# Spreading the weight sums of a quantized feed-forward layer over its pieces, with contiguous weight pieces

## The diff under test

- The weight sums are spread: VectorE makes one gate/up sum after each of the pieces 2 to 5 of six, GpSimd one down sum after each of the first four pieces of the next six, behind that piece's store and the load it issues; the drains between GpSimd's sums become waits on a semaphore.
- In the summing iterations ScalarE's queue issues the loads of the pieces, not GpSimd's.
- The host lays out Wqkv, w_gate and w_up so that each piece is contiguous in HBM; the Wqkv tile on the chip follows. GpSimd issues three Wqkv loads, not one, before the first layer-norm statistics.
- The quantized gate and up weights of every `c` have a solid tile of their own (before, `c` = 1 to 3 shared a strided one).
- The down ring has six buffers of 2048 columns instead of three of 4096 (28 loads a pair, not 14).
- `DN_FILL` moves four down matmuls from unit 3 to unit 2 and begins one product earlier there. On VectorE `add_out(j, 0)` moves to unit 2, behind `s2_sum`; for the first pair `ln_stats(3)`, `act_quant(3)` and `x_sums(1)` move. The transposes of h all come ahead of the output loads.

```diff
-DN_FILL = ((0, 0, 0, 0, 0, 0, 0), (0, 6, 4, 6, 4, 6, 6), (0, 0, 0, 6, 8, 8, 8), (8, 7, 7, 7, 7, 7, 7))
+DN_FILL = ((0, 0, 0, 0, 0, 0, 0), (0, 6, 4, 6, 4, 6, 6), (0, 0, 5, 7, 7, 7, 8), (6, 6, 6, 7, 7, 7, 7))
...
-    wqkvT_h = nc.dram_tensor("wqkvT", [D, 3 * D], F32, kind="ExternalInput").ap()
+    wqkvT_h = nc.dram_tensor("wqkvT", [6, 128, 4096], F32, kind="ExternalInput").ap()
...
-    wgT_h = nc.dram_tensor("wgT", [D, FI], F32, kind="ExternalInput").ap()
+    wgT_h = nc.dram_tensor("wgT", [4, D, 1024], F32, kind="ExternalInput").ap()
...
-        ring = [at(f"ring{i}", [128, 4096], FP8, (42 + 4 * i) * KB) for i in range(3)]
+        ROFF = (46, 48, 50, 52, 142, 209)
+        ring = [at(f"ring{i}", [128, 2048], FP8, ROFF[i] * KB) for i in range(6)]
...
             def quant_store(p):
...
                 if p + 2 < NQ:
                     stage_load(NQ + p + 2)
-                if r == 3:
-                    g.wait_ge(SM["v_tq"], i + 1)
-                    for c in range(2):
-                        g.dma_start(out=wgu_h[2 * qd + c, :, 3:7, m, :], ...).then_inc(SM["s_tq"], 16)
-                if r == 5:
-                    down_sums(i)
-                    g.wait_ge(SM["g_td"], i + 1)
-                    g.dma_start(out=wdn_h[3:7, :, i, :]...).then_inc(SM["s_tqd"], 16)
+                if i >= 1:
+                    down_sum(i - 1, r)
+                if p == NQ - 1:
+                    for r in range(5):
+                        down_sum(i, r)
...
-                g.tensor_tensor(t1, b12, b11, ALU.subtract, saturate=False)
-                g.tensor_tensor(t3, b22, b12, ALU.subtract, saturate=False)
-                g.drain()
-                g.tensor_tensor(t2, b22, t1, ALU.subtract, saturate=False)
-                g.drain()
-                g.tensor_tensor(nt4, b21, t2, ALU.subtract, saturate=False).then_inc(SM["g_td"], 1)
+                if step == 0:
+                    gate_up_store(i)
+                    if i >= 1:
+                        g.wait_ge(SM["s_tqd"], 16 * i)
+                    g.tensor_tensor(t1, b12, b11, ALU.subtract, saturate=False).then_inc(SM["g_ts"], 1)
+                if step == 1:
+                    g.tensor_tensor(t3, b22, b12, ALU.subtract, saturate=False).then_inc(SM["g_ts"], 1)
+                if step == 2:
+                    g.wait_ge(SM["g_ts"], 4 * i + 1)
+                    g.tensor_tensor(t2, b22, t1, ALU.subtract, saturate=False).then_inc(SM["g_ts"], 1)
...
+            def gate_up_store(i):
+                m, qd = i % 4, i // 4
+                g.wait_ge(SM["v_tq"], 4 * i + 4)
+                for c in range(2):
+                    g.dma_start(out=wgu_h[2 * qd + c, :, 3:7, m, :], ...).then_inc(SM["s_tq"], 16)
...
-            load_wqkv(0)
+            for j in range(3):
+                load_wqkv(j)
...
+            def stage_next(n):
+                sc.wait_ge(SM["a_abs"], n - 1)
+                sc.dma_start(out=stage[n % 2][:], in_=quant_src(n % NQ)).then_inc(SM[f"s_sta{n % 2}"], 16)
...
             def quantize(p):
...
-                if p % 6 == 3:
-                    weight_sums(p // 6)
+                weight_sum(p // 6, p % 6)
+            def weight_sum(i, r):
...
+                if r == 2:
+                    if i >= 1:
+                        v.wait_ge(SM["s_tq"], 32 * i)
+                    TT(t1, g1, u1, ALU.subtract, saturate=False).then_inc(SM["v_tq"], 1)
+                if r == 3:
+                    TT(t3, g2, g1, ALU.subtract, saturate=False).then_inc(SM["v_tq"], 1)
...
                 if u == 2 and p >= 1:
                     s2_sum(j)
+                    add_out(j, 0)
...
                 if u == 1 and p >= 1:
-                    add_out(j, 0)
                     s1_sum(j)
```

More of the change, by code:

```diff
@@ L92, in quant_src @@
             m, qd = i % 4 + 4 * (r // 2), i // 4
-            return (wuT_h, wgT_h)[r % 2][m * 128:(m + 1) * 128, qd * 1024:(qd + 1) * 1024]
+            return (wuT_h, wgT_h)[r % 2][qd, m * 128:(m + 1) * 128, :]
         k = i + 16 * (r - 4)
@@ L130, in build_nc @@
             *[f"s_xl{s}" for s in range(NSUB)], *[f"s_xr{s}" for s in range(NSUB)], *[f"s_xo{s}" for s in range(NSUB)],
-            "s_stg0", "s_stg1", *[f"s_qo{i}" for i in range(8)], "s_tq", "s_tqd",
-            *[f"s_wc{c}" for c in range(8)], *[f"s_rw{i}" for i in range(3)],
+            "s_stg0", "s_stg1", "s_sta0", "s_sta1", *[f"s_qo{i}" for i in range(8)], "s_tq", "s_tqd",
+            *[f"s_wc{c}" for c in range(8)], *[f"s_rw{i}" for i in range(6)],
             "s_xb", "s_rl0", "s_rl1", "s_out0", "s_out1",
@@ L179, in build_nc @@
         lns = at("lns", [128, 64], F32, 216 * KB + 896)
-        wstrip = at("wstrip", [128, 7 * 6144], FP8, 0)
-        wsolid = {c: at(f"wsolid{c}", [128, 7 * 2048], FP8, o * KB) for c, o in ((0, 151), (4, 82), (5, 68), (6, 54), (7, 100))}
-        ring = [at(f"ring{i}", [128, 4096], FP8, (42 + 4 * i) * KB) for i in range(3)]
+        COFF = (151, 0, 16, 32, 82, 68, 54, 100)
+        wgu = [at(f"wgu{c}", [128, 7 * 2048], FP8, COFF[c] * KB) for c in range(8)]
+        ROFF = (46, 48, 50, 52, 142, 209)
+        ring = [at(f"ring{i}", [128, 2048], FP8, ROFF[i] * KB) for i in range(6)]
         xnb = at("xnb", [128, D], F32, 96 * KB)
@@ L190, in build_nc @@
         m16 = [[at(f"mh{u}_{b}", [128, D], F16, MOFF[u][b] * KB) for b in range(2)] for u in range(4)]
-        xk1 = [at(f"xk1_{i}", [128, D], F16, (144, 142)[i] * KB) for i in range(2)]
-        xk0 = [at(f"xk0_{i}", [128, D], F16, (146, 209)[i] * KB) for i in range(2)]
+        xk1 = [at(f"xk1_{i}", [128, D], F16, (144, 14)[i] * KB) for i in range(2)]
+        xk0 = [at(f"xk0_{i}", [128, D], F16, (146, 30)[i] * KB) for i in range(2)]
         xS = [at(f"xS_{i}", [128, 1536], F16, (148, 211)[i] * KB) for i in range(2)]
@@ L208, in gu_weight @@
         def gu_weight(c, o):
-            if 1 <= c <= 3:
-                return wstrip[:, o * 6144 + (c - 1) * 2048:o * 6144 + c * 2048]
-            return wsolid[c][:, o * 2048:(o + 1) * 2048]
+            return wgu[c][:, o * 2048:(o + 1) * 2048]
         def xq_row(k):
@@ L298, in load_gu @@
                     sync.wait_ge(SM["t_qkv"], 24 * (nt - 1) + 8 * c)
[L299 to L302, removed]
+                sync.dma_start(out=wgu[c][:], in_=wgu_h[c].rearrange("p o m f -> p (o m f)")).then_inc(SM[f"s_wc{c}"], 16)
             load_ln(0, 0)
@@ L362, in sync_body @@
                 if p >= 1:
-                    for i in range(1, 4):
+                    for i in range(1, 8):
                         hq_transpose(p - 1, i)
@@ L366, in sync_body @@
                     load_out(p - 1, 1)
-                    for i in range(4, 8):
-                        hq_transpose(p - 1, i)
                 for k in (2 * p + 2, 2 * p + 3):
@@ new lines, in down_sum @@
+                if step == 1:
[3 more added lines that the diff above has]
+                    g.tensor_tensor(t2, b22, t1, ALU.subtract, saturate=False).then_inc(SM["g_ts"], 1)
+                if step == 3:
+                    g.wait_ge(SM["g_ts"], 4 * i + 3)
+                    g.tensor_tensor(nt4, b21, t2, ALU.subtract, saturate=False).then_inc(SM["g_ts"], 1)
@@ new lines, in down_sum @@
+                if step == 4:
+                    g.wait_ge(SM["g_ts"], 4 * i + 4)
+                    g.dma_start(out=wdn_h[3:7, :, i, :].rearrange("o p f -> p o f"),
+                                in_=tqd[:].rearrange("p (o f) -> p o f", o=4)).then_inc(SM["s_tqd"], 16)
+            def gate_up_store(i):
+                m, qd = i % 4, i // 4
+                g.wait_ge(SM["v_tq"], 4 * i + 4)
+                for c in range(2):
+                    g.dma_start(out=wgu_h[2 * qd + c, :, 3:7, m, :],
+                                in_=tq[:].rearrange("p (o c f) -> p c o f", o=4, c=2)[:, c, :, :]
+                                ).then_inc(SM["s_tq"], 16)
@@ L425, in load_wqkv @@
             def load_wqkv(j):
-                g.dma_start(out=wqkv[:].rearrange("p (m f) -> p m f", m=8)[:, :, j * 512:(j + 1) * 512],
-                            in_=wqkvT_h.rearrange("(m p) f -> p m f", p=128)[:, :, j * 512:(j + 1) * 512]
-                            ).then_inc(SM[f"s_wq{j}"], 16)
+                g.dma_start(out=wqkv[:, j * 4096:(j + 1) * 4096], in_=wqkvT_h[j]).then_inc(SM[f"s_wq{j}"], 16)
             def rstd(t):
@@ L441, in gpsimd_body @@
             g.drain()
-            load_wqkv(0)
+            for j in range(3):
+                load_wqkv(j)
             for s in range(NSUB):
                 rstd_first(s)
-            for j in range(1, 6):
-                if j == 5 and nt > 1:
-                    rstd(1)
+            for j in range(3, 6):
                 load_wqkv(j)
@@ L453, in gpsimd_body @@
                 g.dma_start(out=c_bias[row:row + 1, :], in_=bproj_h).then_inc(SM["s_bias"], 16)
+            if nt > 1:
+                rstd(1)
             stage_load(0)
@@ L463, in gpsimd_body @@
                 for c in range(24):
[L464 to L467, removed]
```

(95 more changed lines are left out.)

25 lines of the change are left out of this document (8 added, 17 removed).

## What the kernel has to compute

```python
def _L0_attn_ref(x, Wqkv, Wproj, bproj):          # 1024 wide, 16 heads
    qkv = jnp.einsum('bnm,fm->bnf', x, Wqkv).reshape(b, n, N_HEADS, -1)
    q, k, v = ...
    attn = jax.nn.softmax(jnp.einsum('bnhd,bngd->bnhg', q, k) / SCALE, axis=-1)
    out = jnp.einsum('bnhg,bngd->bnhd', attn, v).reshape(b, n, -1)
    return jnp.einsum('bni,mi->bnm', out, Wproj) + bproj

def _weight_quant(w):                             # values -1, 0, 1
    scale = 1.0 / jnp.clip(jnp.mean(jnp.abs(w)), 1e-05)
    return jnp.clip(jnp.round(w * scale), -1.0, 1.0) / scale
def _act_quant(x):                                # 8 bits, by row
    scale = 127.0 / jnp.clip(jnp.max(jnp.abs(x), axis=-1, keepdims=True), 1e-05)
    return jnp.clip(jnp.round(x * scale), -128.0, 127.0) / scale
def _bitlinear(x, w):
    return jnp.einsum('bsi,oi->bso', _act_quant(x), _weight_quant(w))
def _L0_ffn_ref(x, w_gate, w_up, w_down):         # 1024 -> 4096 -> 1024
    return _bitlinear(silu(_bitlinear(x, w_gate)) * _bitlinear(x, w_up), w_down)

x = x + _L0_attn_ref(_layernorm(x), Wqkv, Wproj, bproj)
x = x + _L0_ffn_ref(_layernorm(x), w_gate, w_up, w_down)
```

## Baseline

| | before |
|---|---|
| median of 3 runs | 3842.06 us (3836.8 to 3844.47) |
| profiled execution, its own time | 3843.28 us |
| span of its slowest core | 3841.7 us |
| spans of the 8 cores | 3784.3 to 3841.7 us |

### One profiled run, no edit

The page is one execution under the profiler, slowest core; times in us unless marked ns, Lnnn a source line. Parts: engine busy times, 40 slices in busy tenths (PEclk is TensorE's granted clock), DMA queues, the critical chain, the costliest instruction groups (busy, mean ns, idle before and its releaser), DMA issues.

```text
span 3841.7 us, 89088 instructions; the slowest of 8 cores (3784.3 to 3841.7 us)
## 1 busy us (share of the span) xinstructions
PE 3534.2 (92%) x34498; PEld 1960.8 (51%) x34498; DVE 2661.2 (69%) x3545; ACT 1509.2 (39%) x1922; POOL 914.3 (24%) x1186
## 2 busy tenths in 40 slices
PE   6999897888898778999999999999999999999996
PEld 5776675666666643444444444344444444444442
DVE  2443346777777657878778777778878787777773
ACT  2555552332232233443343344334434333433441
POOL 1111112333333202322222232223223222322322
PEclk9999998999899899999999999999999999999998
DMA  9767765555565665776777667767767767777766
GB/s 190 192 184 193 197 187 152 159 159 166 164 183 160 180 207 116 178 181 172 173 190 170 180 181 177 153 178 180 175 181 178 177 172 178 179 175 179 177 174 170
DMA packets 504670, 674.03 MB, mean 175 GB/s; under 512 B 356992, under 2 KB 363392, under 8 KB 503552
## 3 DMA queue, kind: packets, MB, share of 16 engines
q0 software_dynamic: 106928, 366.01, 35.6%
q1 hardware_dynamic: 397328, 302.32, 32.7%
HBM read 501.49 MB, written 89.13 MB: 154 GB/s over the span
## 4 chain that ended last, share of the span: by engine, by line
PE 66%; DMA 13%; DVE 6%; issue 5%; DVEq 4%; POOL 2%; SPq 2%; ACT 1%; POOLq 1%; ACTq 0%
PE pp L681 34%; PE pp L704 17%; PE pp L550 9%; DMA ring<-wdn_scr 5%; PE pp L629 3%; DMA dA<-mh 2%; DMA stage<-wgT 2%; DVE q L1018 2%; DMA stage<-wuT 1%; SPq L269 1%; DVEq L1017 1%; DMA xk<-xnb 1%; PE pp L552 1%; PE pp L532 1%; DMA wqkv_sb<-wqkvT 1%
## 5 line engine op out<-in xcount | busy, mean ns | idle before, releaser
L704 PE MATMUL pp<-ring,dA 128*128 128x512 fp8e4 x3584 | 874.8, 381 | 77.7 <-DMA ring<-wdn_scr 40.0
L550 PE MATMUL pp<-xn_fm,wqkv_sb 128*64 128x256 bf16 x6144 | 767.1, 281 | 34.5 <-issue 18.5
L552 PE MATMUL pp<-xn_fm,wqkv_sb 128*64 128x256 bf16 x6144 | 768.0, 282 | 14.3 <-issue 14.3
L550 PEld LDWEIGHTS pp<-xn_fm,wqkv_sb 128*64 128x64 bf16 x6144 | 665.1, 113 | 95.4 <-issue 68.3
L552 PEld LDWEIGHTS pp<-xn_fm,wqkv_sb 128*64 128x64 bf16 x6144 | 664.9, 113 | 15.2 <-issue 15.0
L681 PE MATMUL pp<-wsolid,xk 128*128 128x512 fp8e4 x2560 | 615.5, 382 | 7.0 <-DMA wsolid<-wgu_scr 4.8
L704 PEld LDWEIGHTS pp<-ring,dA 128*128 128x128 f16 x3584 | 348.6, 98 | 519.8 <-issue 114.7
L482 POOL DMA_DIRECT2D ring<-wdn_scr x448 | 249.6, 557 | 1456.8 <-PE pp L704 1334.4
L681 PE MATMUL pp<-wsolid,xS 128*128 128x512 fp8e4 x1920 | 457.7, 380 | 12.4 <-DVE T L1092 12.4
L681 PEld LDWEIGHTS pp<-wsolid,xk 128*128 128x128 f16 x2560 | 251.5, 98 | 314.0 <-issue 17.0
L1117 DVE SCALAR_TENSOR_TENSOR m<-T,agm,T 128x1024 f32<-128x1024 f32 x256 | 350.0, 1367 | 33.3 <-issue 9.0
(11 more groups left out here) (108 smaller groups left out, 3848.9 us busy)
## 6 DMA issues: line engine op xcount, KB each, us to landing
ring<-wdn_scr POOLq DMA_DIRECT2D x448, 512.0 KB, 5.0
x_ln<-x SPq DMA_DIRECT2D x64, 512.0 KB, 8.5
stage<-wuT POOLq DMA_DIRECT2D x64, 512.0 KB, 6.0
stage<-wgT POOLq DMA_DIRECT2D x64, 512.0 KB, 6.6
x_res<-x SPq DMA_DIRECT2D x64, 512.0 KB, 12.0
stage<-wdT POOLq DMA_DIRECT2D x64, 512.0 KB, 4.7
xnew_scr<-x_res SPq DMA_DIRECT2D x64, 512.0 KB, 6.6
xnb<-xnew_scr SPq DMA_DIRECT2D x64, 512.0 KB, 4.6
```

The lines of the kernel that those rows point to most:

```text
L550: t.matmul(bank[0:64, hh * 256:(hh + 1) * 256], w, xf[:, m * 512:m * 512 + 256], start=(m == 0), stop=(m == 7))
L552: ins = t.matmul(bank[64:128, hh * 256:(hh + 1) * 256], w, xf[:, m * 512 + 256:(m + 1) * 512], start=(m == 0), stop=(m == 7))
L704: ins = t.matmul(P[4 + i % 2][:], rows[i][:, m * 128:(m + 1) * 128], ring[w % 3][:, (m % 8) * 512:(m % 8 + 1) * 512], start=(m == 0 and i ...
```

## Expected

Quantizing iterations were taken as paced by the store-load-wait loop, the feed-forward stage by a TensorE full but for ring waits. 45 + 20 - 12 + 5 = 58 us off 3842 gave 3784 us, within 3748 to 3826.

## On the chip

New time over old: 0.9843, so faster.

The changed kernel takes 3783.5 us (median of 4 runs); the ratio to the kernel before is 0.9843, with a 95% interval of 0.9806 to 0.9879, some 60 us faster. The prediction was 3784 us.

The account below looks back on a forecast made before the run.

Parts of the forecast that it names:

- The quantizing loop: Attention's nine quantizing iterations: GpSimd stores a piece, issues the next load, VectorE waits; moving sums out of the way returns 45 us.
- The floor under the quantizing iterations: Quantizing iterations take 89 us each, summing ones 80; the difference over nine, about 82 us, is the most that can return.
- The summing iterations: Attention's summing iterations: the loads that ScalarE now issues are off the path, so 0 us.
- The ring: Feed-forward stage: TensorE is full but for 40.0 us of ring waits; six half pieces allow finer refilling, 20 us back.
- The early second sum: Feed-forward unit 2: five matmuls need the second sum of dA and first output addition one product earlier; 12 us lost.
- its way to a slower kernel: Early sum and its addition hold TensorE 2.5 us in each of 31 pairs, ring gives nothing: 3870 us; slower 0.07.
- The contiguous Wqkv pieces: Wqkv loads: contiguous pieces return 5 of 12.9 us of waits.

## Looking back

### Why the prediction was right in its total, and wrong in its terms

The kernel became 60 us faster because its quantizing iterations became 82 us shorter (756 to 675 us) and its summing iterations 28 us (469 to 442 us), while the start lost 13 us and the feed-forward stage 33 us. Two causes carry the gain: the weight sums no longer stand in one go ahead of the next load (42 us of the quantizing iterations), and the gate and up weights lie in HBM so that each piece is contiguous (30 us of the quantizing iterations and 26 of the summing ones). The forecast of 58 us met the total by luck: its terms erred in opposite directions.

The runs told here each undo one part in a kernel that copies x and h where the changed kernel transposes them by DMA; without the transposition its output is not the layer's, and its attention stretches are within 8 us of the changed kernel's.

- **The quantizing loop, mechanism right, mis-sized: 45 us forecast, 82 measured.** The prediction saw GpSimd's block of four sums stand ahead of the next store and load, and VectorE wait for the piece. TensorE's waits behind the copies of xn_fm, in which it saw that loop, fell from 45.7 us (43.0 of them in these iterations) to 3.0. With the sums of both engines put back into one go the stretch grew by 42 us, so the spread as a whole gave nearly what was forecast. But GpSimd's block is not all of it: put back alone it cost the kernel 22 us, where both engines' sums together cost 35. What the prediction left out is the layout: with the gate and up weights strided in HBM again, the stretch was 30 us longer than in a run of the contiguous layout on the same chip. The two make 72 of the 82 us, if they add up, which no run with both undone shows; the rest is not attributed.
- **The floor under the quantizing iterations was none.** The prediction took the pace of the summing iterations, 80 us each, as the best that the quantizing ones could reach. After the change these run at 79 us each (675 us over the 8.58 iterations that the prediction counts), and the summing ones at 75. Some 21 of the 82 us are the matmuls' own time, 638 us before at a granted clock of 0.94 in the stretch and 617 us after at 0.98. With the sums in one go the clock fell again, to 0.95. No run separates the clock from the waits.
- **The summing iterations, forecast as 0, gave 28 us.** The prediction looked only at who issues the loads, and there it was right: with GpSimd issuing them again the stretch did not grow (446 and 439 us). The step that failed is that it took the contiguous pieces for neutral. With the strided layout alone put back the stretch is 469 us, 26 us over a run of the contiguous layout on the same chip. On core 2 of these two runs a gate piece then lands 5.5 us after its issue instead of 4.3, and ScalarE waits 17 us for pieces instead of 5. That its copies of the qkv products, which TensorE needs, wait behind is argued from the order on ScalarE's queue; no row shows it. The Trainium skill ("DMA: Bandwidth & Descriptors", section "Latency and other measured facts") lists copies that slow down when the rows of a tile start at certain large powers of two apart in HBM, and advises to pad that distance or to lay tiles out contiguously. The runs here agree in direction with rows of 4 KB that start 16 KB apart, which is far below the distances listed there; why it is so no run shows.
- **The ring, forecast as 20 us back, gave little.** TensorE's waits for the ring were 33 us before and 27 after (medians of the cores, from 1420 us on; on the slowest core of each 36.1 and 36.8 in the body of the stage). The prediction took them for a matter of the buffers' size. With the transposes replaced by copies they fell to 5 us, so what they wait out goes mostly with the transposes' traffic, and half-size pieces of the same ring changed little of that. The order of the down matmuls changed together with the ring; no run has the half pieces alone beside the transposes.
- **The early second sum, forecast as 12 us lost, cost more: it is the main part of the 33 us of the feed-forward stage.** The change lets the down matmuls begin one product earlier and puts the first output addition behind the second sum of dA, the operand of these matmuls. The prediction named that hazard, but put a loss in every pair only into its way to a slower kernel, at 2.5 us each. It came in every pair, at 1.2 us (core 2): 49 waits for an addition, one or two in a pair, of about 0.7 us, 36.8 us together where there were 1.4 before. One stands ahead of the five matmuls that were brought forward. The other stands ahead of the last two down matmuls of the same unit (the third of a pair's four), for the third addition, which the prediction did not name. With the old order and the old place of the addition put back together the stage fell from 2488 to 2440 us on one chip, 38 us of it TensorE's idle time.
- **The contiguous Wqkv pieces, forecast as 5 us back, came with 13 us lost.** The 12.9 us of waits for Wqkv did go. But three loads instead of one are issued ahead of the statistics, and the work on the second block of tokens starts at 27.9 us instead of 12.7. The step that failed is that the prediction read a wait off the list without asking what the loads moved forward would displace. This is read from the two traces; no run tested it alone.

### What to carry to other kernels

When a stretch is set by a loop of store, load and compute, look at what stands between a store and the next load on the issuing queue, and at how long the load takes to land: here the two gave 42 and 30 of 82 us. A host layout that makes each loaded tile one contiguous block costs no device time. When dependent matmuls are moved one product earlier on the critical engine, what they wait for has to move with them; here an addition they wait for was put later instead. Loads brought forward should not pass the data that the first instruction waits for.

### What the runs showed of the hardware

- Tiles of 128 rows of 4 KB cost more when the rows start 16 KB apart in HBM than when they are adjacent, while all 8 cores load. Between two runs on one chip the gate pieces landed after 5.5 to 6.2 instead of 4.3 to 4.6 us in the summing iterations (medians of each of the 8 cores), and after 6.1 to 7.1 instead of 4.9 to 5.6 us in the quantizing ones. The up pieces, laid out alike, were delayed less (4.3 to 5.3 instead of 4.1 to 4.3 us in the summing iterations). The queue of the pieces took 41 to 42% of the DMA engines' time for 45 to 47 MB, instead of 33 to 35% for 47 to 49 MB.
- Where the kernel before has a drain on GpSimd between dependent 128x512 sums of 1.10 us, GpSimd sat idle 82.2 us in 16 times on core 2, up to 11.7 us at a time. What it waited for the trace does not show.
- Replacing transposes by DMA with copies of the same bytes in 256-byte chunks took TensorE's waits for another queue's 256 KB loads from 27 to 5 us (medians of the cores), and the DMA engines' busy share from 0.72 to 0.64 in that stage.
